# The second stage of an attention and FFN kernel written out without a loop, and x loaded four tokens in a row per partition

### What does this kernel compute?

```python
q = (x @ Wq.T).reshape(b, t, 16, 16); k = x @ Wk.T; v = x @ Wv.T      # x after the layer norm
logits = einsum('btnh,bsh->bnts', q, k) * 16 ** -0.5
mask = abs(pos[:, None] - pos[None, :]) <= 64
out = einsum('bnts,bsh->btnh', softmax(where(mask, logits, -1e30)), v)
x = x + out.reshape(b, t, 256) @ Wf.T + bf
x = x + (_layernorm(x) @ W.T + b) + _layernorm(x) @ (up_aux @ (lora_up @ (lora_down @ down_aux))).T
```

### What was edited?

The second stage's loop is replaced by all its steps written out. In the first stage, a tile of x is loaded with tokens 4p to 4p+3 in partition p (4 KB in a row in HBM) where before tokens p, 128+p, 256+p and 384+p went there (four pieces of 1 KB). Each transpose accordingly writes every fourth column of the PSUM bank, so that the columns are in the order of the tokens as before.

```diff
         def p2_loop(engine, step, first=2, last=BLOCKS + 5):
 
-            for n in range(first, UNROLL):
-                step(n, n % UNROLL)
-            with engine.Fori(1, BLOCKS // UNROLL - 1) as t:
-                for u in range(UNROLL):
-                    step(UNROLL * t + u, u)
-            for n in range(BLOCKS - UNROLL, last):
+            for n in range(first, last):
                 step(n, n % UNROLL)
...
-                sp.dma_start(xt[:, par], x[bass.ds(ld * TILE, TILE), :].rearrange("(j p) f -> p j f", p=P)
+                sp.dma_start(xt[:, par], x[bass.ds(ld * TILE, TILE), :].rearrange("(p j) f -> p j f", j=TJ)
                              ).then_inc(s_x1[par], 16)
...
-                            mm = pe.transpose(bank[c][:, j * P:(j + 1) * P],
+
+                            mm = pe.transpose(bank[c][:, j:TILE:TJ],
                                               xn[:, 1 - par, j, c * P:(c + 1) * P], idf[:])
```

### What did one profiled run look like?

One profiled execution on the slowest core, in us unless ns is written; L12 is line 12 of the kernel. 1 busy time (PEld: TensorE's weight loads), 2 busy tenths in 40 slices (PEclk: granted clock), 3 DMA queues, 4 the chain that ended last, 5 costly groups with the idle time before them and its releaser, 6 DMA issues.

```text
span 529.9 us, 16484 instructions
## 1 busy us (share of the span) xinstructions
PE 502.3 (95%) x4700; PEld 339.1 (64%) x4700; DVE 422.3 (80%) x1115; ACT 360.0 (68%) x787; POOL 387.1 (73%) x852
## 2 busy tenths in 40 slices
PE   2999899869999999999999999999999999999995
PEld 1455445436777667777777776777777777777763
DVE  6788788657888878888888888888888888888852
ACT  2566666656777767777777777777777777777762
POOL 1467677665777777788788777877887787788863
PEclk9999999979999999999999999999999999999999
DMA  8489998598546555564646556565655556662211
GB/s 242 141 248 276 304 299 295 166 263 174 146 123 139 133 128 137 122 146 111 148 110 151 119 141 135 123 155 116 159 119 140 140 133 146 132 153 67 65 34 40
DMA packets 144898, 81.09 MB, mean 153 GB/s; under 512 B 101818, under 2 KB 130272, under 8 KB 144864
## 3 DMA queue, kind: packets, MB, share of 16 engines
q1 hardware_dynamic: 144711, 80.65, 59.7%
q10 hardware_dynamic: 153, 0.04, 0.0%
HBM read 56.12 MB, written 23.76 MB: 151 GB/s over the span
## 4 chain that ended last, share of the span: by engine, by line
PE 78%; issue 5%; POOL 4%; SPq 3%; DVE 3%; DMA 3%; ACT 2%; ACTq 0%; POOLq 0%; DVEq 0%
PE bank L481 13%; PE pvbank L585 10%; PE qbank L570 10%; PE bank L500 10%; PE pvbank L520 10%; PE pvbank L527 7%; PE bank L506 4%; PE qbank L419 4%; PE qbank L555 3%; PE qbank L576 2%; DMA xt<-in_x 2%; SPq L328 2%; POOL qp L900 2%; PE qbank L563 1%; POOL rs L890 1%
## 5 line engine op out<-in xcount | busy, mean ns | idle before, releaser
L818 DVE TENSOR_REDUCE mx<-bank 128x3 f32<-128x432 f32 x372 | 194.8, 552 | 14.1 <-PE bank L481 8.1
L678 ACT ACTIVATE pm<-bank 128x512 f32<-128x512 f32 x256 | 145.4, 599 | 15.2 <-PE bank L500 10.8
L481 PE MATMUL bank<-kg,qs 113*128 113x144 bf16 x992 | 114.0, 227 | 0.9 <-DVE mx L818 0.7
L481 PEld LDWEIGHTS bank<-kg,qs 113*128 113x128 bf16 x992 | 79.3, 98 | 36.3 <-issue 19.6
L500 PE MATMUL bank<-qs,kg 116*128 116x256 bf16 x512 | 78.3, 274 | 2.3 <-DMA qs<-mt 1.3
L570 PE MATMUL qbank<-wcen,x2T 128*128 128x256 f32 x256 | 69.6, 394 | 0.9 <-ACT x2T L709 0.9
L833 DVE STREAM_TRANSPOSE ot<-pvbank 128x512 f32<-128x512 f32 x64 | 45.9, 717 | 29.5 <-PE pvbank L527 29.5
L585 PE MATMUL pvbank<-wf,onT 128*128 128x256 f32 x256 | 69.0, 392 | 0.5 <-ACT onT L719 0.5
L520 PE MATMUL pvbank<-pm,vm 128*32 128x256 f32 x1024 | 67.3, 382 | 0.1
L696 ACT COPY qs<-qin 96x1024 f32<-96x1024 f32 x64 | 66.1, 1033 | 0.0
L419 PE MATMUL qbank<-xnT,wq 128*128 128x512 f32 x128 | 63.5, 621 | 0.0
(11 more groups left out here) (81 smaller groups left out, 854.9 us busy)
## 6 DMA issues: line engine op xcount, KB each, us to landing
qin<-q_scratch SPq DMA_DIRECT2D x96, 256.0 KB, 4.1
q_scratch<-qp SPq DMA_DIRECT2D x16, 768.0 KB
vm<-v_scratch SPq DMA_DIRECT2D x64, 144.0 KB, 2.6
xt<-in_x SPq DMA_DIRECT2D x16, 512.0 KB, 5.9
xr<-in_x SPq DMA_DIRECT2D x32, 256.0 KB, 3.0
out_y<-ob SPq DMA_DIRECT2D x32, 256.0 KB, 2.5
kt<-k_scratch SPq DMA_DIRECT2D x96, 24.0 KB
k_scratch<-kp SPq DMA_DIRECT2D x16, 96.0 KB
```

The source lines that it names most:

```text
L481: mm = pe.matmul(tile[:, (i - first) * GWIN:(i - first + 1) * GWIN], qs[0:KMASK, u % RING, g, 8 * hp:8 * hp + 8].rearrange("k h q -> k (h ...
L678: act.activation(pm[:, par, 2 * j:2 * j + 2].rearrange("p g c -> p (g c)"), tile[:, :], ACT.Exp, scale=SCALE).then_inc(s_ex, 1)
L818: dve.tensor_reduce(mx[:, par, first:past], score_bank(n, j)[:, 0:(past - first) * GWIN].rearrange("p (k c) -> p k c", c=GWIN), AX.X, ALU. ...
```

### How long did it take before?

| what | value |
|---|---|
| time, median of 3 runs | 532.16 us (530.99 to 533.7) |
| the profiled execution's own time | 531.74 us |
| its span | 529.9 us |
| PE busy | 502.3 us (95%) |
| DVE busy | 422.3 us (80%) |
| POOL busy | 387.1 us (73%) |
| ACT busy | 360.0 us (68%) |
| DMA, 40 to 100 us: share, rate | 0.88, 275 GB/s |
| DMA, 230 to 280 us: share, rate | 0.57, 134 GB/s |

### Did it help?

Faster: a run takes 1.6% less time than it did.

The changed kernel takes 524.39 us (median of 4 runs, 523.71 to 524.7), beside 532.9 us for the kernel before. The ratio is 0.9844, with a 95% interval of 0.9812 to 0.9875. In the profiled executions the span fell from 529.9 to 522.9 us, by 7.0 us. The medians lie 8.5 us apart; the four runs of the kernel before lie between 530.99 and 533.7 us, and the profiled execution of it took 531.74 us, beside 524.7 us after.

What follows compares the result with a forecast made beforehand. The prediction took TensorE to bound the second stage and a chain mostly over GpSimd the first. It summed 532.2 - 6.9 (loop steps) - 1.0 (loads of x) + 0.3 (transposes) = 524.6 us, range 520.5 to 529.0 us.

Steps and rivals of the forecast that it cites:

- main term: Second stage: the loop's 48 steps, at the written-out pace of 6.23 us, take 299.0 us, 6.9 us less.
- the mechanism under it: Second-stage loop: register-made counts and addresses, and SyncE's later loads with the maxima store behind them, cost 0.14 us per step.
- term for the first stage: First stage: 4 KB pieces shorten two loads of x by 1 us together; transposes writing every fourth column cost 0.3 us.
- The strongest way to a slower kernel: Second stage: fetching 48 more written-out steps falls behind, adding 6 us, about 538 us; slower by over 0.5% had chance 0.05.

### Why was the prediction right?

The prediction gave 524.6 us, and the kernel takes 524.39 us. Its main term and the mechanism under it were right; its term for the first stage reached the end of that stage and was lost behind it. That the two times lie 0.2 us apart is partly luck: the forecast saving was 7.6 us, the medians lie 8.5 us apart and the profiled spans 7.0 us.

**The pace of the second stage.** The prediction took the written-out steps that the old kernel already had, 6.23 us each on both sides of the loop, and put 48 steps of the loop at that pace: 299.0 us in place of 305.93, 6.9 us less. The 48 steps now take 299.26 us, 6.67 us less. This is the main cause of the measured outcome: of the 7.0 us by which the profiled span fell, 6.67 us come from these steps. The new load of x and the new transposes alone, with the loop kept, took 531.57 us beside 531.96 us for the kernel before (ratio 0.9988, interval 0.9954 to 1.0022). The missing quarter of a microsecond is one step of 6.39 us, 0.16 us over the others, and the rounding of 6.23. In that step two loads of queries took SyncE 3.00 us to issue, where they take 1.23 to 1.38 us in other steps, and the loads of keys and the store of the maxima came later behind them: the store was issued at 337.23 us and landed at 339.51, and the matmuls that need it started at 339.56 us.

**Why the loop was slower.** The prediction put the 0.14 us per step down to counts and addresses made from registers, and to a SyncE that issues its loads late with the store of the maxima behind them. The 0.14 us is an average: the usual step of the loop takes 0.07 us more, and longer ones, up to 7.38 us, make up the rest. Both causes are there, and each was shown by itself. With the loop put back on TensorE alone, the usual step went from 6.23 to 6.30 us and the 48 steps cost 3.99 us more. Behind ScalarE's copy of the queries, the first weight load of the scores then starts 0.13 us after the copy ends, where it starts 0.06 us after it in written-out code. In the loop a register instruction of TensorE waits for the copy, and the weight load comes behind it; written out, the weight load waits for the copy itself. That this instruction is the cause is read from the trace; no run takes it away alone. With the loop put back on SyncE alone, the 48 steps cost 5.42 us more, and with SyncE still in its loop but its seven key loads split over two steps, nothing (299.10 us, 523.58 us in all). So SyncE's part is one store of maxima that stands behind seven loads. The two parts don't add up: with the loop on both engines the 48 steps cost 5.48 us, so beside TensorE's 3.99 us SyncE's loop adds 1.49 us. With the loop on all five engines and the same load of x, they cost 5.99 us. With the loop put back on ScalarE, VectorE and GpSimd, the 48 steps cost only 0.73 us more: what these three engines do to make counts hardly reaches the path.

**What bounds a step.** The prediction called the second stage bound by a TensorE that is busy all the time. That is loosely true: between 180 and 230 us PE is busy for 50.00 of 50 us after the change. But between 230 and 280 us of the kernel before it was busy for 49.98 of 50 us too, with steps of 6.30 us and more. Each step holds a place where TensorE's next weight load waits for a copy on ScalarE, and the busy row doesn't show it. The waits of the kernel after (engine, tile and line, released by: us in total, times, longest) do:

```profile
PEld bank L477 <- ACT qs L692: 19.9, 60, 0.3
```

**The first stage.** The prediction expected the two loads of x that stand in the chain to shorten by 1 us, and the transposes to cost 0.3 us. The loads took 0.67 us less (3.66 and 6.40 us became 3.43 and 5.96); over all 16 tiles the median from issue to landing was 5.9 us before and 5.0 to 5.6 us in the seven traces with the new load. The transposes had 0.5 us more of busy PE in this trace, but in the same seven one transpose takes 273 to 282 ns on average, and 277 ns before, so no cost of the columns shows. The chain was said to run mostly over GpSimd: that holds from about 42 to 89 us, and from 9 to 38 us it runs over TensorE. The chain reached the normalization that stood at 89.76 us at 88.62 us, 1.14 us earlier, but the step at which the old loop began (step 8) only 0.25 us earlier. This was the step that failed: the gain was to reach the end, and most of it was lost between the stages. There TensorE waits 2.31 us in both kernels for maxima on VectorE, its granted clock falls, and it stayed low longer after the change (0.76 on average from 105 to 126 us, and 0.84 before). The windows of the kernel after (window, its length, busy us of PE, PEld, DVE, ACT and POOL, granted clock, DMA share, GB/s):

```profile
105.00:108.00 3.00, 2.86 (x14) 1.22 (x12) 0.82 (x2) 1.57 (x6) 2.23 (x4) 1.00 1.08 305
108.00:111.00 3.00, 0.81 (x4) 0.35 (x4) 2.09 (x5) 1.89 (x4) 2.08 (x3) 0.83 0.95 279
111.00:114.00 3.00, 2.49 (x16) 1.79 (x16) 1.95 (x5) 0.79 (x2) 2.16 (x6) 0.50 0.73 162
114.00:117.00 3.00, 1.69 (x10) 1.02 (x9) 1.24 (x3) 1.68 (x3) 1.24 (x3) 0.50 1.02 313
117.00:120.00 3.00, 3.00 (x29) 1.39 (x28) 0.45 (x2) 1.31 (x2) 1.56 (x5) 0.50 0.72 159
120.00:123.00 3.00, 2.23 (x22) 1.28 (x18) 2.45 (x6) 1.05 (x3) 1.24 (x3) 0.97 1.05 262
```

The same windows of the kernel before:

```profile
108.00:111.00 3.00, 1.05 (x9) 0.52 (x7) 1.24 (x5) 1.61 (x4) 1.30 (x4) 1.00 0.92 300
111.00:114.00 3.00, 2.08 (x14) 1.20 (x15) 2.68 (x6) 0.48 (x2) 2.77 (x7) 0.80 0.79 161
114.00:117.00 3.00, 2.03 (x14) 1.34 (x14) 0.63 (x2) 1.98 (x5) 1.47 (x3) 0.50 1.06 309
117.00:120.00 3.00, 2.66 (x31) 1.14 (x28) 1.34 (x3) 1.64 (x3) 1.57 (x7) 0.57 0.85 199
120.00:123.00 3.00, 2.07 (x21) 1.23 (x17) 2.20 (x5) 0.80 (x3) 1.74 (x4) 1.00 0.95 250
```

A clock of 0.50 is 1.2 GHz, 1.00 is 2.4 GHz. In both kernels the clock falls in or right behind a window in which PE was busy for little of the time (0.81 and 1.05 of 3 us). The stretch from the second stage's first matmuls with the values to the next ones, one step later, took 125.25 - 117.41 = 7.84 us after the change and 125.49 - 118.38 = 7.11 us before.

The seven traces with the new load bear this out. All of them start the last normalization but one of the first stage earlier than the kernel before, at 86.91 to 88.25 us where it stood at 89.33. Three of them have the clock of the kernel before, 0.84 from 105 to 126 us, and reach step 8 at 148.50 to 149.12 us, 1.3 to 1.9 us ahead of its 150.42. The other four have 0.76 and reach it at 149.92 to 151.02 us. So the first stage did hand over its gain, and the clock between the stages kept or ate it. There is one trace of the old load among these, the clock was not set by any run, and what makes it stay low longer in some executions is open.

**Fetching.** The strongest way to a slower kernel was that the written-out code would be fetched too slowly. The instruction queues moved 0.90 MB in place of 0.41 MB, and the steps ran at 6.23 us throughout but for the one of 6.39 us, so it cost nothing that shows. Its price in the prediction, about 538 us, was 6 us on top of the old kernel's 532; on top of the forecast's own 524.6 us, the same 6 us give about 531 us.

The Trainium skill, on its page "Runtime: NRT & Kernel Launch" (section "Instruction fetch mechanics"), says that instructions stream in ahead of use, with the next block fetched while the current one runs, and that a taken branch breaks this and stalls the fetch where its target isn't in the two pages that are held. The trace agrees with the first: 72 packets of instructions and no slower steps. The price of a branch isn't seen apart here: with the loop put back on TensorE alone, two of its eight steps in a turn take 6.36 to 6.41 us, in place of 6.30 us.

### What carries over to other kernels?

If a kernel runs the same step both in a loop and written out, compare the two paces in its trace before changing anything: that difference, times the steps of the loop, was the gain here to within 0.3 us. Then ask which engine's loop costs: here the engine on the path (3.99 us) and the queue whose one small store stands behind a row of loads (5.42 us alone, 1.49 us beside the first), and hardly the other three (0.73 us). A store that another engine waits for should not stand behind seven loads that nobody waits for yet; splitting that row took SyncE's cost away without writing anything out on SyncE.

### What did the runs show of the hardware that was not expected?

- The costs of two loops were not additive: 3.99 us on TensorE and 5.42 us on SyncE were 5.48 us together. Such parts can't be summed from runs that change one at a time. The matmuls' wait for the store fell from 4.0 to 1.1 us in the trace. In part SyncE's rows of issues were shorter there (eleven of twelve took 9.02 to 9.20 us, where six took 9.54 to 9.92 us with SyncE's loop alone); whether the slower steps of TensorE cause that, and leave the store more time besides, was not tested.
- A register instruction that waits for an event, ahead of the weight load that needs it, goes with 0.07 us more when the event comes last (0.13 us from the event to the weight load, against 0.06 us where the load waits for it itself).
- SyncE's issue of a load of keys took 0.58 us in the loop and 0.60 us written out, by the median; most of the loop's cost lay in gaps of up to 0.43 us ahead of an issue. With the loop on SyncE alone, two rows of six such loads took 5.0 us, by one longer issue each, and most others 4.2 to 4.3 us; what held those is open.
- Transposes that write every fourth column of a bank took 273 to 282 ns on average in seven traces, and 277 ns with adjoining columns in one: no difference shows.
- With the new load in all of them, the granted clock from 105 to 126 us was 0.84 in three executions and 0.76 in four, and the three reached the same step 0.8 to 2.5 us before the four.
